# Attention's layer norm on GpSimd, and the second FFN in attention's token order

## The edit

1. `_ln_pieces` gets an argument for the engine that applies mean and scale; attention passes GpSimd. With three buffers for squares (attention had one) ScalarE issues up to three squares ahead of the matmuls that add them up.
2. The second FFN takes its 512-token chunks in the order of attention's Wo (`x_half`). The layer norm of its first two chunks moves into attention, as side work from group 16 and group 25 on, and writes to the place of the Q weights, after their last use.
3. Side work runs at three points within a group, one piece at each, and not three pieces at its end.
4. The output is stored in rows of 2048 tokens, once per block of 128 features, when its last chunk is done; before, it was stored in pieces of 512 tokens.

```diff
+        def early():
+            for k in range(3):
+                square(k)
         def squares(k0, k1):
...
                 if k1 < 8:
+                    if len(xsq) == 3:
+                        for k in range(k1, min(k1 + 3, 8)):
+                            square(k)
                     return
...
-                need("ve", st["rstd"], S.get(("tmp", b)), S.get("xsum"),
+                need(eng, st["rstd"], S.get(("tmp", b)), S.get("xsum"),
                      *used)
-                t = tk("ve", lambda e: e.tensor_tensor(
-                    out=tmp[b], in0=xc(k), in1=mean, op=ALU.subtract))
-                need("ve", t)
+                x = xc(k)
+                t0, m0 = by_shape(tmp[b], x), by_shape(mean, x)
+                t = tk(eng, lambda e: e.tensor_tensor(
+                    out=t0, in0=x, in1=m0, op=ALU.subtract))
+                need(eng, t)
...
-                t = tk("ve", lambda e: e.tensor_tensor(
+                t = tk(eng, lambda e: e.tensor_tensor(
                     out=o, in0=a0, in1=a1, op=ALU.mult))
...
-                + [squares(0, 4), squares(4, 8)]
+                + ([early, squares(0, 3), squares(3, 6), squares(6, 8)]
+                   if len(xsq) == 3 else [squares(0, 4), squares(4, 8)])
                 + [apply(k) for k in range(8)])
+    def x_half(self, k, i):
+        return (self.Xv[:, k, :].rearrange("p (q j u) -> p q j u", q=16, j=4)
+                [:, :, i, :])
...
-        for piece in half_pieces(0, True):
-            piece()
+        if first:
+            for piece in half_pieces(0, True):
+                piece()
+        else:
+            S.update(begin["done"])
...
-                    xo = self.Xv[:, m, t0:t0 + 512]
+                    xo = xf(m, h, ch)
...
-                    if not first:
+                    if not first and h == NH2 - 1 and ch == 1:
                         need("sp", S["tmp", b])
                         self.stored = dma(
                             "sp", "f_o",
-                            d["out_fm"][m * 128:(m + 1) * 128, t0:t0 + 512],
-                            xo)
+                            d["out_fm"][m * 128:(m + 1) * 128, :],
+                            self.Xv[:, m, :])
...
-        lsq = [alloc([128, 512], BF16)]
+        lsq = [alloc([128, 512], BF16) for _ in range(3)]
...
-                lambda k: (A["x"][k],), (), False)
+                lambda k: (A["x"][k],), (), False, "gp")
+        xn0 = self.view(SBASE, BF16, [128, 8, 1024])
+        def late(i):
+            return self._ln_pieces(
+                S, ("xn", 0, i), lambda k: self.x_half(k, i),
+                lambda k: xn0[:, k, 512 * i:512 * i + 512],
+                (lsq, lsum, lmean, lrstd, [lsum]), take, drop,
+                lambda k: (wo_x[i, k],), q_last, False, "gp")
...
+            if g == 16:
+                side += late(0)
+            def piece():
+                if side and (g < 16 or len(side) > 8 or g > 24):
+                    side.pop(0)()
+            if g == 25:
+                side += late(1)
             if g + 1 < NG:
                 scores(g + 1)
+            piece()
...
             v_tok(g)
+            piece()
...
             a_tr(g)
-            for _ in range(3):
-                if side:
-                    side.pop(0)()
+            piece()
+        while side:
+            side.pop(0)()
         a_v(NG - 1)
```

More of the change, by code:

```diff
@@ L118, in __init__ @@
         self.w_ready = {}
-        self.before_ffn = {"x": [None] * 8, "buffers": (), "banks": ()}
+        self.before_ffn = {
+            "x": {(h, ch, k): None for h in range(2) for ch in range(2)
+                  for k in range(8)}, "buffers": (), "banks": ()}
         self.after_ffn = {}
@@ L1182, in _ln_pieces @@
     def _ln_pieces(self, S, name, xc, dst, scr, take, drop, ready, used,
-                   sum_on_pe):
+                   sum_on_pe, eng="ve"):
         tk, do, need = self.tk, self.do, self.need
@@ L1193, in sums @@
                 need("gp", *ready(k))
+            xs = by_shape(xsum, xc(0))
             t = tk("gp", lambda e: e.tensor_tensor(
-                out=xsum, in0=xc(0), in1=xc(1), op=ALU.add))
+                out=xs, in0=xc(0), in1=xc(1), op=ALU.add))
             for k in range(2, 8):
@@ L1198, in sums, with square @@
                 t = tk("gp", lambda e, k=k: e.tensor_tensor(
-                    out=xsum, in0=xsum, in1=xc(k), op=ALU.add))
+                    out=xs, in0=xs, in1=xc(k), op=ALU.add))
             st["sum"] = t
+        def square(k):
+            b = k % len(xsq)
+            need("act", S.get(("xsq", b)), *ready(k))
+            st["q", k] = tk("act", lambda e: e.activation(
+                out=by_shape(xsq[b], xc(k)), in_=xc(k), func=AF.Square))
+        def early():
+            for k in range(3):
+                square(k)
         def squares(k0, k1):
@@ L1208, in main @@
                     b = k % len(xsq)
-                    need("act", S.get(("xsq", b)), *ready(k))
-                    sq = tk("act", lambda e, k=k, b=b: e.activation(
-                        out=xsq[b], in_=xc(k), func=AF.Square))
+                    if ("q", k) not in st:
+                        square(k)
+                    sq = st["q", k]
                     if sum_on_pe:
@@ L1335, in fetch_to, with xf @@
                 fetched[0] += 1
-        ln_bank = {6: None, 7: None}
+        def xf(k, h, ch):
+            if first:
+                return self.Xv[:, k, h * TH + ch * 512:h * TH + ch * 512 + 512]
+            return self.x_half(k, 2 * h + ch)
+        ln_bank = {6: begin.get("bank_x"), 7: begin.get("bank_x")}
         def ln_take():
@@ L1348, in half_pieces @@
             for ch in range(2):
-                t0 = h * TH + ch * 512
                 out += self._ln_pieces(
                     S, ("xn", h, ch),
-                    lambda k, t0=t0: self.Xv[:, k, t0:t0 + 512],
+                    lambda k, h=h, ch=ch: xf(k, h, ch),
                     lambda k, h=h, ch=ch: xn[h % 2][:, k, ch * 512:
@@ L1355, in half_pieces @@
                     scr, ln_take, ln_drop,
-                    lambda k, h=h: (S.get(("x", h, k)) or begin["x"][k],),
+                    lambda k, h=h, ch=ch: (S.get(("x", h, k))
+                                           or begin["x"][h, ch, k],),
                     (S.get(("xn_used", h % 2)),), on_pe)
@@ L1370, in _ffn @@
         pair_n = [0]
-        pair_free = {}
+        pair_free = {-1: begin.get("bank_x")}
         def take_pair():
@@ L1380, in _ffn @@
         need("gp", *begin["buffers"])
+        need("sp", *begin["buffers"])
         need("pe", *begin["banks"])
-        for piece in half_pieces(0, True):
-            piece()
+        if first:
+            for piece in half_pieces(0, True):
+                piece()
+        else:
+            S.update(begin["done"])
         done_w2 = {}
@@ L1457, in _ffn @@
                     need("ve", t)
-                    xo = self.Xv[:, m, t0:t0 + 512]
+                    xo = xf(m, h, ch)
                     S["tmp", b] = tk("ve", lambda e, b=b, xo=xo:
                                      e.tensor_tensor(
-                        out=xo, in0=tmp[b], in1=xo, op=ALU.add))
+                        out=xo, in0=by_shape(tmp[b], xo), in1=xo,
+                        op=ALU.add))
                     S["x", h, m] = S["tmp_used"] = S["tmp", b]
-                    if not first:
+                    if not first and h == NH2 - 1 and ch == 1:
                         need("sp", S["tmp", b])
@@ L1571, in qkv_block @@
             S["qkv"] = p
+            if w == NU - 1 and i == 0:
+                q_last[0] = p
             src = pb[:, 0:256].rearrange("p (t c) -> p t c", c=8)
@@ L1705, in a_v @@
             drop(bi, o_ev[g])
+        q_last = [None]
         wo_n = [0]
@@ L1728, in wo_block @@
             wo_mm[n] = p
-            need("ve", p, S["ln_used"])
-            xo = (self.Xv[:, m, :].rearrange("p (q j u) -> p q j u", q=16, j=4)
-                  [:, :, i, :])
+            need("ve", p, S["xs_hi", 0], S["xs_hi", 1])
+            xo = self.x_half(m, i)
             t = tk("ve", lambda e: e.scalar_tensor_tensor(
@@ L1735, in wo_block @@
                 op0=ALU.add, op1=ALU.add))
-            wo_x[m] = t
+            wo_x[i, m] = t
             drop(bi, t)
@@ L1791, in _attn, with by_shape @@
         self.before_ffn = {
-            "x": [wo_x[k] for k in range(8)],
+            "x": {(h, ch, k): wo_x[2 * h + ch, k] for h in range(2)
+                  for ch in range(2) for k in range(8)},
+            "done": {("xn", 0, ch): S["xn", 0, ch] for ch in range(2)},
             "buffers": (S["qkv"], wo_mm[wo_n[0] - 9], o_ev[NG - 1],
                         a_ready[NG - 1], at_ev[NG - 1], S["ln_used"]),
-            "banks": (o_ev[NG - 1], wo_x[7])}
+            "banks": (o_ev[NG - 1],), "bank_x": wo_x[NU // 2 - 1, 7]}
     def _store_out(self):
         self.need("sp", self.stored)
+def by_shape(v, like):
+    if len(like.shape) == 3:
```

(2 more changed lines are left out.)

## What the kernel has to compute

```python
x = x + mamba(layernorm(x), ...)        # selective scan, width 2048, 16 states
x = x + ffn(layernorm(x), w1, b1, w2, b2)
x = x + attention(layernorm(x), Wq, bq, Wk, bk, Wv, bv, Wo, bo)
x = x + ffn(layernorm(x), w1, b1, w2, b2)   # the same weights again
# layernorm: (x - mean) / sqrt(var + 1e-5) over the 1024 features
# attention: 16 heads of 64, "n, s, e = x.shape", all with all within groups
#   that the reshape of the reference makes, softmax in f32
# ffn: bw = mean(|w|, axis=1) * sign(w);  gelu(x @ bw1.T + b1) @ bw2.T + b2
```

## Where the time went without the edit

| what | value |
|---|---|
| median of 3 runs | 3261.96 us |
| the profiled execution's own time | 3267.86 us |
| span on its slowest core | 3266.2 us |
| TensorE busy (matmuls) | 2492.8 us, 76% |
| VectorE busy | 1874.4 us, 57% |
| ScalarE busy | 1863.5 us, 57% |
| GpSimd busy | 1247.2 us, 38% |
| loads of 256 KB (w1c, w2c), issue to landing | 2.6 and 3.1 us |
| loads of 512 KB (w, op_bf), issue to landing | 3.7 and 6.4 us |

### One profiled run, no edit

One profiled execution on the slowest core, in us unless ns is written; L12 is line 12 of the kernel. 1 busy time (PEld: TensorE's weight loads), 2 busy tenths in 40 slices (PEclk: granted clock), 3 DMA queues, 4 the chain that ended last, 5 costly groups with the idle time before them and its releaser, 6 DMA issues.

```text
span 3266.2 us, 47261 instructions; the slowest of 8 cores (3212.5 to 3266.2 us)
## 1 busy us (share of the span) xinstructions
PE 2492.8 (76%) x16368; PEld 1159.3 (35%) x16368; DVE 1874.4 (57%) x1924; ACT 1863.5 (57%) x2713; POOL 1247.2 (38%) x622
## 2 busy tenths in 40 slices
PE   5555887678876876765564899899746887799999
PEld 2212332233322333322221344344534663344444
DVE  3267998799979999798853200421367765311001
ACT  2355886578866887788842653653222333563543
POOL 1246896588866887677740200200110000200000
PEclk8867998799988998877777899999878998899999
DMA  5567344645433112443344122131100112114323
GB/s 134 136 108 99 101 107 123 144 110 106 95 119 104 56 59 75 151 132 106 105 125 158 52 78 75 56 122 62 42 7 20 37 37 68 42 62 116 97 74 104
DMA packets 122616, 294.39 MB, mean 90 GB/s; under 512 B 16304, under 2 KB 24944, under 8 KB 119296
## 3 DMA queue, kind: packets, MB, share of 16 engines
q1 hardware_dynamic: 118480, 252.27, 25.3%
q0 software_dynamic: 3904, 39.09, 8.1%
HBM read 304.12 MB, written 60.00 MB: 111 GB/s over the span
## 4 chain that ended last, share of the span: by engine, by line
PE 50%; DVE 17%; ACT 13%; issue 10%; DMA 7%; SPq 1%; POOL 1%; DVEq 0%; ACTq 0%; POOLq 0%
PE ps L1403 13%; PE ps L1438 13%; DVE X L944 10%; ACT AR L910 6%; PE ps L1567 5%; PE ps L587 4%; PE ps L1002 4%; PE ps L789 2%; PE ps L921 2%; PE ps L1722 1%; ACT L910 1%; DVE AR L1263 1%; DMA AR<-x_fm 1%; PE ps L685 1%; DMA AR<-ip_bf 1%
## 5 line engine op out<-in xcount | busy, mean ns | idle before, releaser
L944 DVE TENSOR_TENSOR_SCAN X<-AR,ps 128x512 bf16<-128x512 f32 x1024 | 1208.9, 1244 | 132.6 <-PE ps L921 95.2
L959 POOL TENSOR_TENSOR AR<-X 128x2048 bf16<-128x2048 bf16 x256 | 1040.4, 4064 | 87.7 <-DVE X L944 81.1
L910 ACT ACTIVATE AR<-AR 128x512 f32<-128x512 f32 x1024 | 654.7, 711 | 6.5 <-DVE X L944 5.7
L921 PE MATMUL ps<-AR 64*128 64x128 bf16 x4096 | 221.8, 234 | 397.8 <-DVE X L944 373.4
L1403 PE MATMUL ps<-AR 128*128 128x512 bf16 x2048 | 463.4, 390 | 20.8 <-ACT AR L1331 13.4
L1438 PE MATMUL ps<-AR 128*128 128x512 bf16 x2048 | 445.1, 380 | 7.2 <-ACT AR L1331 7.2
L1194 POOL TENSOR_TENSOR AR<-X 128x512 f32<-128x512 f32 x8 | 10.1, 1264 | 1079.7 <-DVE AR L1263 689.1
L1460 DVE TENSOR_TENSOR X<-AR,X 128x512 f32<-128x512 f32 x64 | 43.6, 692 | 652.6 <-ACT AR L1452 652.6
L921 PEld LDWEIGHTS ps<-AR 64*128 64x128 bf16 x4096 | 134.4, 100 | 573.0 <-issue 571.6
L1002 PE MATMUL ps<-AR 128*128 128x512 bf16 x1024 | 323.3, 447 | 4.6 <-POOL AR L959 4.6
L1331 ACT ACTIVATE AR<-AR 128x1024 bf16<-128x1024 bf16 x256 | 258.0, 1046 | 117.0 <-DMA AR<-w2c 111.7
(11 more groups left out here) (136 smaller groups left out, 2493.9 us busy)
## 6 DMA issues: line engine op xcount, KB each, us to landing
X<-w SPq DMA_DIRECT2D x64, 512.0 KB, 3.7
AR<-w1c SPq DMA_DIRECT2D x128, 256.0 KB, 2.6
AR<-w2c SPq DMA_DIRECT2D x128, 256.0 KB, 3.1
AR<-ip_bf SPq DMA_DIRECT2D x112, 256.0 KB, 4.1
AR<-x_fm SPq DMA_DIRECT2D x80, 256.0 KB, 5.6
AR<-op_bf SPq DMA_DIRECT2D x32, 512.0 KB, 6.4
AR<-cdg SPq DMA_DIRECT2D x48, 256.0 KB, 3.5
X<-ip_pk SPq DMA_DIRECT2D x16, 512.0 KB, 3.7
```

Source lines behind the costliest of these rows:

```text
L910: f = lambda e, n=n: e.activation(out=dec[P % 4][:, n, :], in_=dtt[s % 2], func=AF.Exp, scale=av[:, c, 2 * p + n:2 * p + n + 1])
L921: f = lambda e, tb=tb, h=h: e.matmul(self.bank(2 * (P % 2) + h)[:, tb * 128:tb * 128 + 128], vT[s % 2][64 * h:64 * h + 64, tb * 128:tb * 1 ...
L944: f = lambda e, n=n, init=init: e.tensor_tensor_scan(out=hh[J % 4][:, 2 * (P % 2) + n, :], data0=dec[P % 4][:, n, :], data1=src[:, :, n], ...
L959: S["hc", J] = tk("gp", lambda e: e.tensor_tensor(out=hc[J % 2], in0=hh[J % 4], in1=cbc[q % 2][:, 4 * j:4 * j + 4, :], op=ALU.mult))
```

## Measured

Faster: a run takes 2.5% less time than it did.

The changed kernel takes 3184.04 us (median of 4 runs) against 3257.38 us for the kernel before on the same chip (4 runs): a ratio of 0.9753, 95% interval 0.9717 to 0.9789. Forecast were 3189 us and a range of 3160 to 3222 us.

What follows compares the result with a forecast made beforehand. The prediction took VectorE to pace attention's first 164 us. Its terms: first part -60, seam -33, statistics inside attention +15, last store +5, sum -73 us, giving 3189 us, range 3160 to 3222.

Steps and rivals of the forecast that it cites:

- Attention's first part: Attention up to the first Wo block: moving sixteen subtraction and multiplication pairs from VectorE to GpSimd shortens it by about 60 us.
- 76 us for two quiet ones: Attention: a later unit takes 41.5 us, so two without Wo need about 76 us; the first two take some 162.
- 20 us of stall: Attention's first part: TensorE's queue waits for the second chunk's sums behind the first chunk's eight pairs; 20 us left for it.
- 5 us for statistics: Attention's first part: some 5 us left for the layer norm's statistics.
- A pair on GpSimd: Attention's layer norm: subtraction plus strided multiplication (2.5 to 3.5 us) takes some 4.5 us; eight pairs take 36.
- The seam: Between attention and second FFN: with both chunks normalized inside attention, about 33 us go.
- Its return inside attention: Attention's second half: the moved layer norm's statistics come back on TensorE, ScalarE and in waits, 15 us.
- The store of whole rows: Kernel's end: the last store grows from 256 KB to 1 MB and is exposed, about 5 us.
- The way to slower: First Wo block: 10 us strided multiplications on GpSimd bring second-chunk rows 180 us late; about 3285 us; slower 0.03.

## Review

### Why the prediction was right, and where its steps were not

The main cause: attention's first part (first Q/K/V matmul to first Wo matmul) went from 228.4 to 164.0 us, because VectorE, which paced it, lost two things. One is the layer norm's sixteen pairs of a subtraction and a multiplication: moved to GpSimd alone they took 47.8 us off. The other is most of its wait for the layer norm's statistics: the new side work (three buffers of squares, and pieces spread over a group) alone took 40.0 us off, the buffers by themselves 30.0 us. Both together gave 64.4 us, since the two overlap by 23.4 us. TensorE's granted clock rose in that part from 0.76 to 0.89 (core 0) as its gaps closed; what of the 64.4 us the clock gave is in these numbers and was not taken apart. The other gain is the second FFN's first layer norm, moved into attention: 36.1 us less at the seam (last Wo matmul to the second matrix's first block), 20.4 us more in attention's second part (first to last Wo matmul), 15.7 us net. The sum of all parts is -80.5 us; forecast was -73 us.

- Attention's first part, forecast -60 us, measured -64.4 us. The size was right, with luck, and its attribution was not. The prediction took the first two units of attention down from 162 us to 76 us for two quiet ones, plus 20 us of stall and 5 us for statistics, and read all of the excess as pairs on VectorE. The first softmax multiplications of the first and of the third unit, before and after on the slowest core, show two units of 161.2 and 98.7 us:

```profile
2328.20 1.23 DVE L1645 TENSOR_TENSOR AR<-AR 128x1024 bf16<-128x1024 f32 x1
...
2489.40 1.23 DVE L1645 TENSOR_TENSOR AR<-AR 128x1024 bf16<-128x1024 f32 x1
```

```profile
2327.90 1.23 DVE L1677 TENSOR_TENSOR AR<-AR 128x1024 bf16<-128x1024 f32 x1
...
2426.58 2.89 DVE L1677 TENSOR_TENSOR AR<-AR 128x1024 bf16<-128x1024 f32 x1
```

  The sum of 101 us is met, but the 20 us of stall did not come (next point), so the 76 us (the rows give 83 us with Wo; the 7 us taken off for Wo stand in none) were too little by about as much (98.7 - 5 - 76 = 17.7 us, an estimate), and the two errors cancel. The three buffers of squares and the spread pieces stood in the diff and had no term but 5 us for statistics. The trace before shows the missed term: VectorE idle for 35.2 us, in two waits (core 0), each until TensorE had stepped through the squares of a chunk, one at a time behind a single buffer. With the pairs put back on VectorE in the changed kernel, 40.0 of the 64.4 us stayed, and three buffers alone gave 30.0 us of them.
- Twenty microseconds of stall for the second chunk's sums behind eight pairs on GpSimd: it did not come. The time line of the changed kernel's slowest core has the last sums end at 2397.48 us (2389.15 + 8.33) and TensorE takes them up at 2402.85 us, without a wait:

```profile
2389.15 8.33 POOL L1201 TENSOR_TENSOR AR<-AR,X 128x512 f32<-128x512 f32 x6
...
2402.85 1.02 PE L1241 MATMUL ps<-AR 128*128 128x512 f32 x2
```

- A pair on GpSimd, forecast some 4.5 us: 3.9 us (starts of two pairs at 2354.17 and 2358.11). A size that was nearly right.
- The seam, forecast -33 us: -36.1 us. With that layer norm put back at the seam and all else changed, the seam took 170.6 us, as before the change.
- Its return inside attention, forecast +15 us: +20.4 us, a term that was sized too small. The layer norm put back at the seam took the second part from 248.5 to 228.5 us, so all of it is that layer norm. TensorE's busy time carries 12.2 us of it (201.89 against 189.71 us on core 0), 7.8 us of that for the statistics' own matmuls, and the granted clock's fall from 0.96 to 0.93 has a part in the rest; the other 8 us are waits, 7.2 us of them for ScalarE's squares. The clock was not in the estimate.
- The store of whole rows, forecast +5 us: -0.4 us in the median of the cores. The last store's issue stood 4.1 us before the end of the span (3185.46 of 3189.6), before the change 2.6 us (3263.63 of 3266.2): 1 MB in place of 256 KB lengthens the tail by 1.5 us, not five. On six of eight cores the rest took 338.3 or 338.4 us. On the two slowest of this part it took 344.0 and 347.7 us; on these the loads of the second matrix, behind the 1 MB stores, landed after 7.3 and 7.8 us (medians; 5.4 us on core 0), and TensorE stood 5.1 and 8.6 us for ScalarE's step on them. The first of the two is the slowest core of that execution, whose time is the metric: there the rest took 3.9 us more than on the slowest core before (340.1 us). That the loads stand behind the stores is read from the order of issue; no run changed the stores alone.
- The way to slower, a strided multiplication of 10 us on GpSimd: it took 2.39 us, where the prediction's sum had 2.5 to 3.5 us.

### What to carry to other kernels

When an engine paces a stage, count its waits with its work: a wait that another engine's in-order queue puts on it (here a single buffer that made TensorE go through eight squares one by one) can be worth as much as instructions taken off it: 31.1 us less of that wait made the part 30.0 us shorter. A total that comes out does not show this; only runs that make one move at a time do. Two reliefs of the same engine can overlap (here 87.8 us added up, 64.4 us measured), so a term for each, added up, can be too much, and a change that makes both must be taken apart by runs before either gets the credit. Work that moves from a bare seam into a busy stage can be paid again there: here more than half came back (20.4 of 36.1 us).

### What was not expected of the hardware

- GpSimd and VectorE hold each other up. VectorE's softmax multiplication L1677, which reads two operands from on-chip memory, took 1981 ns on average in core 0's first part (11 of them) where it took 1268 ns before: 7.9 us in all (21.8 against 13.9 us), a sixth of the 47.9 us that the pairs had taken of VectorE there (36.9 and 11.0 us). With the pairs put back on VectorE it took 1230 ns, with the pairs alone moved 1910 ns, so it is the pairs on GpSimd that lengthen it. In the time line of the slowest core it begins beside a GpSimd multiplication and lasts 2.86 us, and GpSimd's next subtraction takes 1.58 in place of 1.27 us:

```profile
2376.72 2.37 POOL L1279 TENSOR_TENSOR AR<-AR 128x512 bf16<-128x512 f32 x1
...
2376.84 2.86 DVE L1677 TENSOR_TENSOR AR<-AR 128x1024 bf16<-128x1024 f32 x1
2379.23 1.58 POOL L1271 TENSOR_TENSOR AR<-X,AR 128x512 f32<-128x512 f32 x1
2379.62 1.21 DVE L1660 TENSOR_REDUCE AR<-ps 128x8 f32<-128x1024 f32 x1
```

  L1660 and L1663, the softmax steps with an operand in the matmul banks, kept their 1.22 us. The Trainium skill's page SBUF — State Buffer, section "SBUF: two separate sides", says that a VectorE instruction with two inputs in this memory and a GpSimd instruction that reads it shut each other out for a whole instruction. The trace agrees that the two delay each other. That one waits out the whole of the other it does not show: the GpSimd multiplication above had 2.25 us to run when VectorE's began, so that one would have lasted some 3.5 us (an estimate, 2.25 us and its own 1.23 us), and it lasted 2.86 us.
- A strided bf16 result costs both engines, each by its own factor: on GpSimd 2.39 us (to attention's rows) against 1.27 us (to the FFN's contiguous rows); on VectorE 2.31 against 0.69 us.
- The same kernel has two lengths of attention's first part on cores that agree otherwise: 163.6 to 164.4 us on six cores and 157.3 and 157.7 us on two. Core 0 (164.3 us) was granted a mean clock of 0.89 and core 4 (157.3 us) 0.91; VectorE was busy 100.61 and 96.65 us. Nearly all of that difference is the multiplication L1677, which took 1.64 us on average on the two short cores and 1.97 to 1.99 us on the six others, which fits its meeting GpSimd's work less often there. Five of eight cores took the shorter way in the run with the layer norm at the seam, which is the 6.5 us by which its median differs there. What decides between them stays open.
